# Three of seven early convolutions in halves among the first by-query steps, the first exchange in order of its parts, and the down weights loaded behind the maxima

### What is the reference?

```python
h = conv(pixel_values, conv_w, stride 16) + conv_b + pos_emb          # 32 x 25 x 192
h = concatenate([h, quantised_embedding(x_txt)], axis=1)              # 32 x 153 x 192
x = layernorm(h)
q, k, v = x @ Wq.T + bq, x @ Wk.T + bk, x @ Wv.T + bv                 # 12 heads of 16
scores = einsum("bhid,bhjd->bhij", q, k) / 4 + chebyshev_bias
h = h + einsum("bhij,bhjd->bhid", softmax(scores), v)
x = layernorm(h)
h = h + expert_shared(x) + sum_e(combine_w[e] * expert_e(x))          # expert: silu(x@g) * (x@u) @ d
```

### Which lines change?

Convolutions 5, 6 and 7 are taken out of the run ahead of the first by-query steps; each is issued in two halves of three matmuls, behind steps 3 to 8 of group 0, into banks 6 and 7. The other banks and waits follow from that. In the first exchange the DMAs of a share are issued part by part (high, middle, low), each behind its own part, and no longer all behind the low part. The load of the down weights moves from ahead of the image store to behind the loads of the negated maxima of group 0.

```diff
@@ -192,7 +192,9 @@
 
         QK_BANK = [7, 6]
         GU_BANKS = [(3, 4), (2, 5), (0, 1)]
-        CONV_BANK = [4, 5, 0, 1, 2, 3, 4, 5]
+        CONV_BANK = [4, 5, 0, 1, 2, 6, 7, 6]
+        CONVS_EARLY = 4
+        HALF_CONV_AT = {3 + i: (CONVS_EARLY + 1 + i // 2, i % 2) for i in range(2 * (G - 1 - CONVS_EARLY))}
         V_BANK = [6, 4, 6, 4]
         CTX_BANK = [6, 6, 6, 6, 6]
         X2_BANK = [7, 7, 7, 6, 7]
@@ -284,11 +286,11 @@
         def exchange_share(eng, n, share, products):
 
             t, r0, r1, stack, parts, h0 = SHARES[share]
-            qk_low.wait(eng, n, 2 * t + 2)
-            qk_mid.wait(eng, n, 2 * t + 2)
-            for i in products:
-                eng.dma_start(stack[i:BIAS0:len(parts), h0:h0 + (r1 - r0) // HD],
-                              qk_parts[r0:r1, t, parts[i]]).then_inc(stacks_in.handle, 16)
+            for part, ready in enumerate((qk_high, qk_mid, qk_low)):
+                ready.wait(eng, n, 2 * t + 2)
+                for i in (p for p in products if parts[p] == part):
+                    eng.dma_start(stack[i:BIAS0:len(parts), h0:h0 + (r1 - r0) // HD],
+                                  qk_parts[r0:r1, t, parts[i]]).then_inc(stacks_in.handle, 16)
 
         def pass_waits(eng):
 
@@ -394,12 +396,13 @@
             load_ids(1)
             exchange_first()
             load_late_weights()
-            sp.dma_start(w_down[:], a["w_down"]).then_inc(down_loaded, 16)
             store_images()
 
             def group(g, first=False, left=2):
 
                 load_neg_max(g)
+                if first:
+                    sp.dma_start(w_down[:], a["w_down"]).then_inc(down_loaded, 16)
                 if left > 1:
                     load_ids(g + 2)
                     load_image(g + 2)
@@ -998,16 +1001,19 @@
                     ins = mm(out, l, r, start=(i == 0), stop=(i == 4))
                 return ins
 
-            def conv(n):
-                pe.wait_ge(patches_in[n], 16)
-                if n == 6:
-                    img_tokens.wait(pe, 0)
-                if n == 7:
-                    img_copied.wait(pe, 0)
-                for c in range(KCONV):
-                    ins = mm(ps[0:IMGS, CONV_BANK[n], 0:D], patch_of[n][:, IMGS * c:IMGS * (c + 1)], w_conv[:, c],
-                             start=(c == 0), stop=(c == KCONV - 1))
-                ins.then_inc(conv_done.handle, 1)
+            def conv(n, halves=(0, 1)):
+                if halves[0] == 0:
+                    pe.wait_ge(patches_in[n], 16)
+                    if n in (5, 6):
+                        qk_sub.wait(pe, 0)
+                    if n == 7:
+                        img_copied.wait(pe, 4)
+                for half in halves:
+                    for c in range(KCONV // 2 * half, KCONV // 2 * half + KCONV // 2):
+                        ins = mm(ps[0:IMGS, CONV_BANK[n], 0:D], patch_of[n][:, IMGS * c:IMGS * (c + 1)], w_conv[:, c],
+                                 start=(c == 0), stop=(c == KCONV - 1))
+                if halves[-1] == 1:
+                    ins.then_inc(conv_done.handle, 1)
 
             def turn(n, t, x, xn_done, done, bank):
 
@@ -1067,7 +1073,7 @@
 
             def txt_by_query(g, s):
                 if g == 0 and s < 2:
-                    img_copied.wait(pe, [3, 5][s] - 1)
+                    img_copied.wait(pe, [3, 4][s] - 1)
                 if s >= 2:
                     max_txt.wait(pe, g, s - 1)
                 scores_txt(q_stack, k_stack, slice(0, MAX0), s // QUADS, s % QUADS, 2 * (s % 2)
@@ -1075,7 +1081,10 @@
 
             def img_by_query(g, b):
                 if g == 0 and b < 2:
-                    img_copied.wait(pe, [6, 7][b] - 1)
+                    if b == 0:
+                        img_tokens.wait(pe, 0)
+                    else:
+                        img_copied.wait(pe, 0)
                 if b >= 2:
                     max_img.wait(pe, g, b - 1)
                 for t in range(QUADS):
@@ -1206,7 +1215,7 @@
             pe.wait_ge(w_split, 1)
             for i in range(2 * QKC):
                 qk(0, i)
-            for n in range(1, G):
+            for n in range(1, CONVS_EARLY + 1):
                 conv(n)
             pe.wait_ge(tables_in, 16 * 4)
             pe.wait_ge(k_tail_in, 16)
@@ -1222,10 +1231,14 @@
                     txt_by_query(g, s)
                     for b in IMG_ROWS_AT.get(s, ()):
                         img_by_query(g, b)
+                    if first and s in HALF_CONV_AT:
+                        n, half = HALF_CONV_AT[s]
+                        conv(n, (half,))
                     if not first and s < FIRST - 1:
                         down(g - 1, s + 1)
                     if first and s == 10:
                         pe.wait_ge(w_split, 2)
+                        img_copied.wait(pe, 6)
                     if not first and s == 10:
                         comb_done.wait(pe, g - 1, FIRST)
                     if s == 10:
```

### Where does the old version spend its time?

How to read it: one execution, slowest core, us unless ns; L and a number is a source line. 1 busy time by engine, 2 the same in 40 slices (tenths; PEclk the granted TensorE clock), 3 DMA queues, 4 the chain that set the end, 5 groups by cost and what they waited for, 6 DMA issues and landing times.

```text
span 768.4 us, 17106 instructions
## 1 busy us (share of the span) xinstructions
PE 735.7 (96%) x6548; PEld 654.1 (85%) x6548; DVE 494.8 (64%) x1503; ACT 313.5 (41%) x722; POOL 129.7 (17%) x178
## 2 busy tenths in 40 slices
PE   3888999999999999999999999999999999999988
PEld 1675799979998799978998799978999699987987
DVE  6555864878476863869457773868548783758433
ACT  2415562164523563154522554145621645235320
POOL 2234220310212120311203111201203102101000
PEclk8687999999999999999999999999999999999999
DMA  7780022100401013000311004000221004000000
GB/s 233 208 283 9 2 69 87 26 11 21 140 20 25 25 55 101 24 8 26 107 48 30 23 7 153 22 9 26 82 74 26 14 14 151 4 5 27 1 1 24
DMA packets 37932, 42.68 MB, mean 56 GB/s; under 512 B 9287, under 2 KB 34967, under 8 KB 37661
## 3 DMA queue, kind: packets, MB, share of 16 engines
q1 hardware_dynamic: 35403, 37.46, 16.0%
q0 software_dynamic: 1536, 3.15, 1.5%
q10 hardware_dynamic: 912, 0.98, 0.4%
HBM read 13.25 MB, written 4.73 MB: 23 GB/s over the span
## 4 chain that ended last, share of the span: by engine, by line
PE 75%; DVE 17%; issue 3%; DMA 2%; POOL 1%; ACT 1%; SPq 0%; ACTq 0%; DVEq 0%; POOLq 0%
PE ps L998 42%; PE ps L1191 12%; DVE mx L744 6%; PE ps L1099 4%; PE ps L1113 3%; PE ps L1120 3%; DVE mx L751 2%; PE ps L1015 2%; PE ps L1064 2%; PE ps L1008 2%; DVE h L846 2%; PE ps L1130 1%; DVE h L841 1%; PE ps L1056 1%; PE ps L1016 1%
## 5 line engine op out<-in xcount | busy, mean ns | idle before, releaser
L998 PE MATMUL ps<-x2t,w_hi 128*128 128x356 f32 (+1 forms) x1152 | 280.5, 309 | 0.0
L998 PE MATMUL ps<-x2t,w_lo 128*128 128x256 f32 (+1 forms) x768 | 223.9, 303 | 0.0
L998 PEld LDWEIGHTS ps<-x2t,w_hi 128*128 128x128 f32 x1152 | 197.3, 188 | 0.2
L1191 PE MATMUL ps<-w_down,hid 128*128 128x192 f32 (+1 forms) x960 | 183.1, 334 | 1.9 <-DVE h L841 1.9
L830 DVE TENSOR_TENSOR hid<-sg,ps 128x256 f32<-128x256 f32 (+1 forms) x192 | 90.8, 473 | 131.4 <-PE ps L998 110.0
L1191 PEld LDWEIGHTS ps<-w_down,hid 128*128 128x128 f32 (+1 forms) x960 | 154.1, 187 | 5.7 <-DVE h L841 2.2
L998 PEld LDWEIGHTS ps<-x2t,w_lo 128*128 128x128 f32 x768 | 144.3, 188 | 0.0
L566 ACT ACTIVATE sg<-ps 128x256 f32<-128x256 f32 (+1 forms) x192 | 81.3, 424 | 123.7 <-PE ps L998 119.2
L744 DVE TENSOR_REDUCE mx<-ps 128x4 f32<-128x612 f32 x96 | 73.8, 787 | 9.1 <-PE ps L1056 9.0
L846 DVE SCALAR_TENSOR_TENSOR h<-ps,rt,h 128x192 f32<-128x192 f32 (+1 forms) x120 | 49.8, 415 | 33.4 <-PE ps L1191 31.7
L535 ACT ACTIVATE hid<-ps 128x459 f32<-128x459 f32 x96 | 53.2, 554 | 31.8 <-PE ps L1099 22.5
(11 more groups left out here) (130 smaller groups left out, 978.4 us busy)
## 6 DMA issues: line engine op xcount, KB each, us to landing
q_stack<-qk_parts SPq DMA_DIRECT2D x48, 160.0 KB, 2.7
k_stack<-qk_parts SPq DMA_DIRECT2D x45, 160.0 KB, 2.8
q_stack<-qk_parts SPq DMA_DIRECT2D x48, 80.0 KB, 2.1
hid<-in_w_split SPq DMA_DIRECT2D x8, 458.0 KB, 4.7
k_stack<-qk_parts SPq DMA_DIRECT2D x42, 80.0 KB, 2.0
out<-h SPq DMA_DIRECT2D x8, 384.0 KB
hid<-in_patches SPq DMA_DIRECT2D x4, 300.0 KB, 9.5
w_down<-in_w_down SPq DMA_DIRECT2D x1, 1152.0 KB, 8.2
```

The costliest lines, as they stand in the source:

```text
L998: ins = mm(out, l, r, start=(i == 0), stop=(i == 4))
L1191: ins = mm(ps[0:n_tok(t), bank, 0:D], hid[:, CH * e + c, tok_cols(t)], w_down[:, CH * e + c], start=(c == 0), stop=(c == CH - 1))
```

### How long did it take before?

| | before |
|---|---|
| time, median of 3 runs | 767.83 us (767.32 to 768.02) |
| profiled execution: its own time / span of the profile | 770.18 us / 768.4 us |
| TensorE matmul busy | 735.7 us, 96% of the span |
| VectorE busy | 494.8 us, 64% |
| ScalarE busy | 313.5 us, 41% |
| granted TensorE clock, mean | 0.978 |
| chain that ended last, by engine | PE 75%, DVE 17%, issue 3%, DMA 2% |

### What did the forecast say?

TensorE was taken to bound up to 47 us, VectorE then to 58 us, with TensorE setting that stretch after the change. Sum: -2.6 + 2.6 + 2.0 - 0.8 = +1.2 us, hence 769.1 us, range 766.0 to 771.0.

### Did it help?

New time over old: 1.0072, so slower.

The changed kernel took 772.63 us (median of seven runs, 770.17 to 776.65) against 767.83 us before (766.25 to 769.24): ratio 1.0072, 95% interval 1.0048 to 1.0096 (the two medians alone give 1.0063). It is slower by some 4.8 us. The profiled execution has a span of 770.6 us; the profiled execution of before, with 768.4 us, was itself longer (770.18 us) than the timed runs, so the two spans differ by less than the medians. Times inside the first group are therefore compared. The first matmul of the feed-forward starts at 87.54 us before and at 91.71 us after, 4.2 us later; the maxima of the last group come at 676.99 and 680.87 us, still 3.9 us later. At the end the profile of before loses another 1.7 us of its lead; its granted clock from 740 to 750 us was 0.83, that of the changed kernel 1.00.

A forecast was written before the change was run, and what follows sets the result against it.

The forecast's parts named there:

- sum of +1.2 us: Whole kernel: -2.6 + 2.6 + 2.0 - 0.8 = +1.2 us, hence a forecast of 769.1 us.
- TensorE sets the time up to 47 us and VectorE the steps after it: First group: TensorE bounds up to 47 us, VectorE from 47.1 to 58 us, busy 10.02 of 10.9 us.
- The steps start 2.6 us earlier: First by-query scores: convolution 4 ends near 41.4 us, stacks land near 44.7 us, so steps start some 2.6 us earlier.
- 3.7 us of landing: First exchange: its last part, issued near 41.2 us, lands 3.7 us later, at about 44.9 us.
- The order by parts does not speed the queue that ends last: First exchange: issuing in order of parts helps SyncE's queue; ScalarE's queue, which ends last, is not sped up.
- The convolutions make TensorE set the steps: +2.6 us: By-query steps: 5.9 us of added convolutions raise TensorE's 7.62 us to 13.5, above the earlier 10.9: +2.6 us.
- two halves at the low clock +2.0 us: By-query steps: two convolution halves were expected to run at the low clock, adding 2.0 us.
- values at the full clock -0.8 us: Values in the first group: a busier TensorE should run them at the full clock, returning about 0.8 us.
- The price itself: Convolutions: one at the low clock was said to cost 4.16 us against 2.11.
- The added 5.9 us: By-query steps: convolutions 5 to 7, moved inside them, add 5.9 us to TensorE's work there.
- The clock falls in the gap: Before the first scores: TensorE idles some 3.3 us, after which the granted clock was expected to be low.
- The later load of the down weights ends no wait: First group: loading the down weights later ends no wait, as they are needed only at the group's end.

### Why was the prediction wrong?

The main cause of the measured loss is that the three moved convolutions put a wait of SyncE on the path. The wait stood in the kernel before too, but ended there unnoticed. By its program SyncE must see the stores of the image tokens end before it stores the negated maxima of the first group. Convolutions 5 to 7 now run inside the by-query steps, so the image stores, which need all of them, are issued at 60.71 us in place of 48.31, just ahead of the maxima, and behind a 458 KB weight load issued at 60.34 us. The maxima were complete at 63.88 us and their store was issued at 65.89; before, 0.08 us lay between. With only that wait moved behind the stores of the maxima the kernel took 770.32 us in place of 772.63, and with the exchange also in its old order 768.66 us in place of 772.91, where the kernel before took 767.94 (ratio 1.0002, 0.9983 to 1.0020). By medians the wait is worth 2.3 and 4.3 us (by the ratios to the kernel before, an estimate, 3.8 and 4.9 us); the profiles show 1.9 and 2.5 us of it. The profile puts the rest into the by-query steps, which took 2.09 us longer, while the earlier start that was to pay for them did not come. With all seven convolutions left early and the rest of the change kept, the kernel took 768.86 us, ratio 1.0009 (0.9996 to 1.0022): without the moved convolutions there is no loss to measure. The weight loads, which also come later now, hold up nothing in the first group behind the maxima: from the first by-key step to the feed-forward are 20.6 us, before 21.0. The prediction forecast 769.1 us (its sum of +1.2 us gives 769.0).

Point by point:

- **TensorE sets the time up to 47 us and VectorE the steps after it.** For the steps right: VectorE was busy 10.02 of 10.9 us. For the first scores right only by a narrow margin: with the seven convolutions early and the exchange in order of its parts, TensorE still waited 0.71 us for the exchange behind them.
- **The steps start 2.6 us earlier.** Wrong, and the first step that failed. The prediction took 3.7 us of landing, the median of three transfers, from an issue near 41.2 us. The last of the three, which ends the exchange in ScalarE's queue, took 4.8 us before already, so it landed near 46.0 us and not at 44.9: an estimate from these figures leaves some 1.3 us to be won and not 2.6. In the changed kernel the last was issued at 41.9 us and landed in 5.7 us; the first scores started at 47.84 us, 0.57 us later than before. The gap that opened, 5.89 us, is as long as the three convolutions taken out of it together. Over the kernels with four early convolutions it was 4.4 to 6.5 us, whichever order the exchange had.
- **The order by parts does not speed the queue that ends last.** Right: ScalarE's queue ended its issues at 42.4 us (41.9 before), and putting the old order back left 772.91 us. That this queue ends last does not always hold: in the old order, with SyncE's wait moved as well, the last part in SyncE's queue took 6.6 us, and in ScalarE's 4.4.
- **The convolutions make TensorE set the steps: +2.6 us, two halves at the low clock +2.0 us, values at the full clock -0.8 us, in all 3.8 us longer.** The mechanism is right, the size was too large: 15.04 us from the first scores to the transpose in place of 12.95, so 2.1 us. TensorE was busy 14.56 of the 15.04 us (before 9.67 of 12.95), VectorE 11.34. The mis-sized term is the low clock: one half ran at it, 1.84 us against 1.16, not two, so 0.7 us in place of 2.0. The price itself was read from a convolution of 4.16 us whose stretch has a granted clock of 1.00 in the profile, so that row does not show it; in five other kernels with the same moved halves the first half took 1.9 to 2.2 us, in two of them the second 1.3 and 1.5, which bears the price out. The added 5.9 us were set on TensorE's 7.62 us of before, which had run at a mean granted clock of 0.76; in the changed kernel the scores of the text queries took 5.87 us of TensorE in place of 6.24. From the last by-query scores to the transpose it took 1.41 us in place of 2.24, the 0.8 us that was forecast.
- **The clock falls in the gap.** The rows bear it out: after 5.89 us of idle TensorE the granted clock was 0.50 (the lower level, 1.2 GHz) up to 51.5 us and the first half convolution took 1.84 us; the later ones, behind dense work, took 1.16 at a granted clock of 1.00 (2.4 GHz). The Trainium skill (TensorE: Matmul & The Clock Gate, Part 1: The HAM clock gate) says that the low clock is the default and that activity releases it; the trace agrees for the stretch behind this gap, with these two durations.
- **The later load of the down weights ends no wait.** Right, and it says too little: with the exchange in its old order, putting that load back ahead of the image stores made SyncE wait 7.4 us for them in place of 2.5, and the kernel took 776.53 us in place of 772.91, with intervals that overlap.
- **Not in the sum at all: SyncE's wait for the image stores**, 1.9 us in the profile. The prediction followed TensorE and the DMA engines, and did not ask what SyncE, held up by the later convolutions, had still to do before the maxima. Its sum put this wait at nothing.

What stays open: whether the order by parts costs one or two tenths of a per cent. With the wait moved, it took 770.32 us by parts (ratio 1.0023, 1.0007 to 1.0039) and 768.66 us in the old order (1.0002, 0.9983 to 1.0020); the intervals overlap. It also stays open why the wait is worth more by the times than the single profiles show, and what of the 2.09 us of longer steps stands behind the loss that is left in the order by parts.

### What carries over to other kernels?

Work that is pushed later on one engine delays everything that another engine's program order puts behind it; before moving it, list what each queue still does between that work and its next urgent transfer, and put waits for completions that nobody urgently needs behind the urgent issue. Work that hides a transfer gives back, when it is moved, only the time by which the transfer has landed earlier: here, by an estimate, some 1.3 us before the change, and nothing after it. Take the landing of the last transfer in a crowded stretch, not a median, for the end of an exchange.

### What did the runs show of the hardware?

The last 160 KB part in ScalarE's queue took 3.8 to 4.8 us to land in the four kernels with the exchange in its old order, and 5.7 to 6.2 us in three with the exchange by parts; in a fourth, with SyncE's 458 KB weight load held back, it took 4.7 us. These are single profiles, and no run shows which of the two, the order or the load, makes the difference: with the old order the weight load beside it did not keep it from 3.8 us. The Trainium skill (DMA: Bandwidth & Descriptors, Queues, rings and completion order) says that SyncE and ScalarE have rings on the same 16 DMA engines, each of which takes turns between the queues that have work. The step from 5.7 to 4.7 us agrees with it, and does not prove it; the scatter with the old order, 4.4 against 6.5 us of waiting, is not explained by it. In the changed kernel the image stores, 450 KB, were issued from 60.71 us and, by the end of SyncE's wait, had landed by about 65.8 us with one weight load of 458 KB just ahead of them; with 1152 KB of down weights ahead as well, they were issued from 60.56 us and had landed by about 70.5 us.
